# Every second layer-0 edge gather waits for an event of the expert network

### What does this kernel compute?

```python
h = (x_flat @ W_gat).reshape(M, HEADS, NUM_EXPERTS)
a_src = (h * att_src).sum(-1); a_dst = (h * att_dst).sum(-1)
e = leaky_relu(a_src[src] + a_dst[dst], negative_slope=0.2)   # src: one gathered row per edge
ee = exp(e - segment_max(e, dst)[dst])
alpha = ee / (segment_sum(ee, dst)[dst] + 1e-16)
agg = segment_sum(h[src] * alpha[:, :, None], dst) + b_gat
scores = _layernorm(agg, ln_gamma, ln_beta)...mean(1)
w = softmax(top_k(scores, 2))
for ei in range(NUM_EXPERTS):                                  # 4 experts, D=256, hidden 512
    hh = gelu(x @ W1[ei] + b1[ei]); out += g[..., None] * (hh @ W2[ei] + b2[ei])
```

### Which lines change?

In the stage of the experts and the edge scores, before the gather of each even column c, GpSimd waits for the expert event `c * 208 // 432 - 6`. There are 208 event numbers, four for each of 52 chunks. Negative numbers, and numbers that stand for no event, give no wait. Odd columns follow without a wait of their own.

```diff
+            EVENTS, SLACK = 2 * ex.CT * ex.CHUNKS, 6
...
                         for c in range(t * BC, (t + 1) * BC):
+                            if c % 2 == 0:
+                                ex.behind(pool, c * EVENTS // (cols - by.n) - SLACK)
                             pool.indirect_dma_start(out=G[:, c, 0:HF + H], out_offset=None, in_=m.gat_src,
                                                     in_offset=bass.IndirectOffsetOnAxis(ap=ed.other[:, c:c + 1], axis=0)
                                                     ).then_inc(rows[t % 2], 16)
```

### What does the profiler show before the change?

One profiled execution on the slowest core, in us unless ns is written; L12 is line 12 of the kernel. 1 busy time (PEld: TensorE's weight loads), 2 busy tenths in 40 slices (PEclk: granted clock), 3 DMA queues, 4 the chain that ended last, 5 costly groups with the idle time before them and its releaser, 6 DMA issues. The chain is left out here.

```text
span 2952.7 us, 46375 instructions
## 1 busy us (share of the span) xinstructions
PE 2231.3 (76%) x15554; PEld 1800.6 (61%) x15554; DVE 1818.1 (62%) x3912; ACT 1369.4 (46%) x3306; POOL 1606.2 (54%) x1506
## 2 busy tenths in 40 slices
PE   4487383554488998999832678787786599999998
PEld 4363151544477777867621566566665557999996
DVE  7889556699557888878759567666665720111113
ACT  4368424775322333368606137776764322334443
POOL 0246565466477777777631655777773244444441
PEclk9799797877589999999956789888886599999999
DMA  3140022400242323332371535666653132456435
GB/s 83 62 136 8 19 62 51 89 1 1 49 110 50 80 68 80 83 67 50 68 180 28 132 101 193 198 201 201 219 186 115 34 125 62 166 178 216 140 111 136
DMA packets 183709, 305.53 MB, mean 103 GB/s; under 512 B 87972, under 2 KB 139818, under 8 KB 172802
## 3 DMA queue, kind: packets, MB, share of 16 engines
q1 hardware_dynamic: 109312, 173.36, 19.8%
q0 software_dynamic: 74224, 130.05, 16.0%
HBM read 267.62 MB, written 107.85 MB: 127 GB/s over the span
## 5 line engine op out<-in xcount | busy, mean ns | idle before, releaser
L2412 POOL DMA_INDIRECT ge_near<-gat_src,s_other x432 | 482.5, 1117 | 137.2 <-issue 137.2
L4013 POOL DMA_INDIRECT he_buf<-wh_dram,s_other x392 | 383.3, 978 | 160.3 <-issue 116.9
L985 POOL DMA_INDIRECT pl_table<-s_key,s_other x272 | 311.4, 1145 | 246.8 <-DMA pl_table<-s_key,s_other 172.1
L3320 ACT ACTIVATE x_hT<-bank,x_w 128x128 f32<-128x128 f32 x448 | 164.4, 367 | 262.6 <-PE bank L3262 231.3
L4133 ACT ACTIVATE he_buf<-he_buf,he_e 128x128 f32<-128x128 f32 x784 | 231.7, 387 | 2.5
L2791 PE MATMUL bank<-arena 128*125 128x256 f32 x800 | 199.8, 394 | 18.6 <-ACT arena L2799 18.6
L3262 PEld LDWEIGHTS bank<-x_xT,x_w 128*128 128x128 f32 x1792 | 208.7, 192 | 2.8
L3262 PE MATMUL bank<-x_xT,x_w 128*128 128x128 f32 x1792 | 209.0, 275 | 0.0
L3272 PE MATMUL bank<-x_w,x_hT 128*128 128x256 f32 x896 | 202.5, 379 | 0.0
L2780 PE MATMUL bank<-XT,arena 128*128 128x250 f32 (+1 forms) x832 | 193.1, 376 | 5.3 <-PEq L74 5.3
L4246 DVE SCALAR_TENSOR_TENSOR he_buf<-he_buf,he_cont 128x256 f32<-128x256 f32 x367 | 178.8, 487 | 28.6 <-issue 0.9
(11 more groups left out here) (796 smaller groups left out, 5959.8 us busy)
## 6 DMA issues: line engine op xcount, KB each, us to landing
he_result<-he_buf SPq DMA_DIRECT2D x24, 2080.0 KB, 7.7
XN<-s_a_dram SPq DMA_DIRECT2D x57, 512.0 KB, 3.7
x_y<-arena SPq DMA_DIRECT2D x48, 224.0 KB
x_x<-zero SPq DMA_DIRECT2D x1, 7196.0 KB, 39.9
x_xs<-x_x SPq DMA_DIRECT2D x56, 128.5 KB, 2.1
ge_near<-gat_src,s_other POOLq DMA_INDIRECT x432
he_buf<-wh_dram,s_other POOLq DMA_INDIRECT x392
arena<-x_y SPq DMA_DIRECT2D x2, 2800.0 KB
```

The source lines that it names most:

```text
L985: pool.indirect_dma_start(out=self.table, out_offset=bass.IndirectOffsetOnAxis(ap=self.goal[:, c:c + 1], axis=0), in_=self.val[:, c:c + 1] ...
L2412: pool.indirect_dma_start(out=G[:, c, 0:HF + H], out_offset=None, in_=m.gat_src, in_offset=bass.IndirectOffsetOnAxis(ap=ed.other[:, c:c + ...
L3320: act.activation(self.hT[u % 2][:, f, :], m.ps[f % 4][:, 0:TS], ACT.Gelu, bias=self.rb1[u % self.B][:, f:f + 1]).then_inc(self.racted, 1)
L4013: pool.indirect_dma_start(out=buf[j][:, c, 0:HF + H], out_offset=None, in_=m.wh_dram, in_offset=bass.IndirectOffsetOnAxis(ap=ed.other[:, t ...
```

### How long did it take before?

| what | us |
|---|---|
| median of three runs | 2954.28 |
| lowest, highest | 2952.59, 2956.46 |
| the profiled execution | 2954.47 |
| its span in the profile | 2952.7 |
| PE busy over the span | 2231.3 (76%) |
| DVE busy | 1818.1 (62%) |
| POOL busy | 1606.2 (54%) |
| ACT busy | 1369.4 (46%) |

### Did it help?

Change in run time: +0.22%.

The changed kernel takes 2959.49 us (median of 28 runs, 2950.48 to 2971.0) against 2953.37 us (median of 28 runs, 2942.07 to 2968.49). The ratio of the two is 1.0022, with a 95% interval of 1.0013 to 1.0032: slower by 4 to 9 us. Single runs scatter by more than that, so the traces have to say where the time went. Two landmarks help: the first and the last expert tile that VectorE keeps (L2809 before, L2812 after, as all lines behind the change move down by three).

The account below looks back on a forecast made before the run. TensorE was taken to bound the kernel; the change removes no work, and its roughly 200 GpSimd waits make no VectorE operation wait longer, so the sum is 0 us on the path: 2954.3 us, range 2950.5 to 2958.5.

Parts of the forecast that it names:

- TensorE bounds the stage: Late in the experts' stage TensorE is busy for 60.00 of 60 us at clock 1.00, GpSimd for 46 to 48.
- the gathers matter only where VectorE waits for them: In the experts' stage VectorE doesn't wait for gathers before the change, so the sum is 0 us on the path.
- The margin: Last gather ends at 1466.47 us, last part first read at 1481.84: some 15.4 us left, less the landing.
- some will hold a gather for one or two us: On GpSimd from column 296 on, some of the new waits delay a gather by one or two us.
- is reset by each event: Over the remaining gathers the delay doesn't add up; at column 428 it is 2.7 us, last gather ending near 1469.
- The border: From column 296, which waits for event 136, the 67th tile, GpSimd's waits are only just met or hold a gather.
- average paces: Over the remaining gathers, 1.49 us per gather by the events (644 us over 432) against 1.43 that gathers take: almost equal.
- the landing: Time for gathered rows to arrive, to be taken off the 15.4 us before the last part's read; no size given.
- The path to slower: Held gathers bunch beside VectorE, 0.15 us more on each of the last 136; final part waits 7 us; 2961; slower: 0.11.

### Why was the prediction wrong?

**The outcome.** No change was forecast, 2954.3 us in a range of 2950.5 to 2958.5; measured were 2959.49 us and a ratio of 1.0022 (1.0013 to 1.0032). The main cause: two of the new waits, before columns 306 and 308, hold GpSimd while VectorE spends 14.6 us on setting up the sort; the gathers stay some 10 us late against the experts, and VectorE then waits 6.66 us for the third of its four parts of gathered columns, with TensorE waiting behind it. With these two waits alone in the kernel the ratio was 1.0029 (1.0017 to 1.0042) and VectorE waited 6.98 us. With all waits set six events further back VectorE didn't wait for rows, and the ratio was 1.0009 (0.9998 to 1.0019). Most of VectorE's wait needs a second thing too: SyncE loads the first expert's output back just then, and the last rows land late beside it.

**Right: TensorE bounds the stage, and the gathers matter only where VectorE waits for them.** That is how the loss came about: where VectorE stood still for 6.66 us, the next expert tile came 6.76 us later than before, and TensorE was busy for 57.74 of the 60 us from 1380 to 1440, in place of 60.00. It stood still for 2.26 us behind VectorE and soon after for 5.72 us in place of 2.72 behind ScalarE, which had waited for VectorE's scores.

**Wrong, and the step that decided: only the last read was checked.** The prediction took the margin from the last gather to the last part's read, 15.4 us, and concluded that no VectorE operation waits longer. That read did keep a margin: in the changed kernel the last rows landed at 1474.92 and were read at 1485.52, 10.6 us later. But VectorE reads the gathered columns in four parts. Before the change the third part's last gather was issued 10.5 us ahead of the read, its rows landed at 1428.23 and were read at 1429.98, a margin of 1.75 us. A delay of some 10 us had nowhere to go there.

**Wrong: "some will hold a gather for one or two us", and the delay "is reset by each event".** The border was placed rightly: the first hold is at column 296. But the holds were judged by average paces, 1.49 us per gather by the events against 1.43. Events aren't spread evenly. In the 14.6 us of the sort's set-up VectorE keeps no tile, and ScalarE makes no hidden half for nearly 9 us of them; gathers of 1.25 us each run into that gap at once. The two holds there were 6.54 and 2.96 us. The event times that show it were in the trace of before: its tiles were kept at 1271.23 and then at 1285.83. Nor was the delay reset: after column 308 no event held a gather until column 422, and GpSimd didn't catch up. From column 308 to 399 it took 142.7 us before and 142.0 after, 1.57 and 1.56 us per gather, with no wait on an event in either. Counted from the first tile kept, the change was 11.2 us late at column 308 and 10.5 us at column 400. The last gather ended at 1473.50 and not near 1469.

**Left out: how long rows take to land.** The prediction named the landing and gave it no size. A gather's rows land 1.4 us after issue in a quiet stretch, but 8.8 us before the change and 7.9 us after it at column 399, where SyncE loads 3125 KB, the first expert's output, back. With this reload two chunks later in the changed kernel the landing took 2.0 us and VectorE's wait fell to 2.49 us. So of 6.66 us the meeting with the reload is worth at least 4.2. It may be up to 6.0 (an estimate): column 399 was issued 1.8 us earlier against VectorE in the trace of the change than in this one, and with a landing of 2.0 us there, VectorE would have waited only 0.7 us. The reload alone has no cost that shows: moved in the kernel before, the ratio was 1.0006 (0.9989 to 1.0022).

The Trainium skill, "DMA: Bandwidth & Descriptors", section "Issuing engines are not separate DMA queues", says that transfers of different engines end up on the same 16 DMA engines and interleave. The landing of 7.9 us beside the reload and 2.0 us without it agree.

**The path to slower had the right size by luck.** The prediction's strongest way to a slower kernel said that gathers beside VectorE's work grow longer by 0.15 us each, that the final part then waits for 7 us, and that the time is 2961. The gathers didn't grow (mean 1117 ns before, 1114 after). A wait of 7 us came, but through two holds and the reload, and at the third part.

**What stays open.** The stage is 7.9 us longer in the pair of traces, of which the wait explains 6.7. The other 1.2 us lie ahead of the third read. The kernel before with SyncE's reload moved two chunks later, which has none of the new waits, shows the same 1.2 us there, and the kernel with only the two waits before columns 306 and 308 shows 3.6 us ahead of the first of them, so it is taken as scatter; this isn't shown. What the waits cost that hold nothing is bounded only by the run with all of them six events further back: at most 0.0019, or 5.6 us, by its interval.

### What carries over to other kernels?

Before tying a producer to another engine's events, look for the longest pause in those events and for every place where its output is read, not only the last; the margin that counts is the smallest one, from landing to read. It isn't the same in every execution or version: at the third part it was 1.75 us in one trace and over 12 us in two others, by whether the last gather fell behind the start of a large transfer. A producer without idle time (here 1.57 us per gather, nearly all of it gather and the 0.30 us of issue) didn't make up a hold of some 10 us in the next 91 gathers, so two waits cost as much as 206. Averages over a stage show neither the pause nor the margin.

### What did the runs show of the hardware?

A wait that is already met costs GpSimd nothing that the trace can show. The change makes 206 waits, 22 of which ended on an event; ahead of the other even columns the gap stays 0.30 us, as it is ahead of the odd ones.

A gather tends to take longer beside VectorE's wide fp16 operations. In the kernel before (timeline of GpSimd, then of VectorE):

```profile
1401.14 1.65 POOL L2412 DMA_INDIRECT ge_near<-gat_src,s_other  x1 [0.30 <-issue]
1403.09 1.00 POOL L2412 DMA_INDIRECT ge_near<-gat_src,s_other  x1 [0.30 <-issue]
...
1406.16 0.95 POOL L2412 DMA_INDIRECT ge_near<-gat_src,s_other  x1 [0.30 <-issue]
...
1400.74 1.22 DVE L1260 TENSOR_TENSOR XN<-arena,row 128x2048 f16<-128x2048 f16 x1 [1.65 <-PE bank L1760]
1402.04 1.23 DVE L1262 TENSOR_TENSOR XN<-XN,arena 128x2048 f16<-128x2048 f16 x1
1403.19 1.85 DVE L1264 TENSOR_TENSOR XN<-arena,row 128x1568 f16<-128x1568 f16 x2
```

The gather at 1401.14 lies beside two wide fp16 operations and takes 1.65 us; the one at 1406.16 finds VectorE idle for most of its time and takes 0.95. The rule isn't strict: the one at 1403.09 lies beside such operations from end to end and takes 1.00. That the gathers need 1.57 us each in this stretch and 1.25 us around column 304 fits this, but no run took these operations away. The Trainium skill, "GPSIMD Engine Reference", section "Specifications", says that GpSimd's SBUF interfaces are shared with VectorE and names instructions with two SBUF inputs among those that contend; these operations have two SBUF inputs; the gather at 1401.14 agrees, the one at 1403.09 does not.

A large transfer issued by SyncE stretches the landing of small gathers beside it from 1.4 us to between 6.5 and 8.8 us at column 399. In the kernel before, SyncE's queue takes nearly all of the DMA engines' time between 1418 and 1430 (packets, MB, share of 16 engines):

```profile
q1 hardware_dynamic: 263, 3.05, 98.9%
```

The other load of 3125 KB in this stage, issued at 1287.08, does the same: the gather of column 319 ended at 1292.75, and its block's last rows landed 12.3 us later. Where the reload was moved to 1443.42 in the changed kernel, the long landing moved with it: the last rows of columns 400 to 415 landed 12.1 us after the last of their gathers. That did no harm, as they are read 19 us later. Nothing in GpSimd's own rows shows this; only the time of landing does.
